# The last layer norm by halves of 128 tokens, and epsilon inside VectorE's aggregate

## The diff under test

The statistics tile grows from 6 to 9 numbers for each token group. Its last three are set once at the start to (0, 0, 128 * epsilon), by two memsets, and the aggregate now reads all nine: the variance that it writes holds epsilon already. GpSimd's addition of epsilon goes, for all eight norms of a core; its power reads the variance straight from the aggregate's output. The last two expert pairs of chunk 1 run token half by token half, each half in a PSUM bank of its own (`ps_y` and `ps_c[0]`), and the very last norm takes the first half after its last matmul: statistics, aggregate, power, normalizing and store are one each for a half. TensorE gets 26 fillers instead of 24 ahead of the transpose of chunk 0's third norm. No other order changes.

```diff
--- before.py
+++ after.py
@@ -168,9 +168,8 @@
         xin = hm.rearrange("p a b -> p (a b)")[:, 0:NT * (TAPS - 1 + L)].rearrange("p (t l) -> p t l", t=NT)
         acc = y2[:, 0:L]
         res = xn
-        stats = sb("stats", [P, 4, NCH, NJ, 6])
+        stats = sb("stats", [P, 4, NCH, NJ, 9])
         mv = sb("mv", [P, 4, NCH, NJ, 2])
-        ve = sb("ve", [P, 4, NCH, NJ])
         rstd = sb("rstd", [P, 4, NCH, NJ])
 
 
@@ -199,7 +198,6 @@
 
         ln_steps = [sem(f"ln_steps{k}") for k in range(4)]
         ln_var = [sem(f"ln_var{k}") for k in range(4)]
-        ln_eps = [sem(f"ln_eps{k}") for k in range(4)]
         ln_rstd = [sem(f"ln_rstd{k}") for k in range(4)]
         ln_done = [sem(f"ln_done{k}") for k in range(4)]
         turned = [sem(f"turned{k}") for k in range(4)]
@@ -216,7 +214,7 @@
         w_first, dA_ready, dA_stored, w_ready, scanned, read_out, y_summed, chained = (
             sem("w_first"), sem("dA_ready"), sem("dA_stored"), sem("w_ready"), sem("scanned"), sem("read_out"),
             sem("y_summed"), sem("chained"))
-        ring_clean = sem("ring_clean")
+        ring_clean, eps_set = sem("ring_clean"), sem("eps_set")
 
         y2_ready, out_done, x1_ready, hT_ready, xs_ready = (
             sem("y2_ready"), sem("out_done"), sem("x1_ready"), sem("hT_ready"), sem("xs_ready"))
@@ -308,6 +306,10 @@
             def store(c):
                 sp.wait_ge(res_ready, c + 1)
                 sp.dma_start(out[c, :, :].rearrange("(j p) d -> p j d", p=P), res[:, c, :, :]).then_inc(stored, DMA)
+
+            def store_half(j):
+                sp.wait_ge(res_ready, 2 + j)
+                sp.dma_start(out[1, blk(j), :], res[:, 1, j, :]).then_inc(stored, DMA)
 
             for c in range(NCH):
                 sp.dma_start(xf[:, c, :, :], x[c, :, :].rearrange("(j p) d -> p j d", p=P)).then_inc(x_loaded[c], DMA)
@@ -331,9 +333,10 @@
                     sp.dma_start(wout_sb[:, :, :], wout.rearrange("(t p) n -> p t n", p=P)).then_inc(tailw_loaded, DMA)
                     sp.dma_start(w1_sb[:, :], w1).then_inc(tailw_loaded, DMA)
                     sp.dma_start(w2_sb[:, :, :], w2.rearrange("(k p) n -> p k n", p=P)).then_inc(tailw_loaded, DMA)
-            for c in range(NCH):
-                store(c)
-            sp.wait_ge(stored, DMA * NCH)
+            store(0)
+            for j in range(NJ):
+                store_half(j)
+            sp.wait_ge(stored, DMA * (1 + NJ))
 
         @block.tensor
         def _(pe):
@@ -526,17 +529,18 @@
                 pe.wait_ge(hm_ready, PAIRS + p + 1)
                 e, half = divmod(p, 2)
                 pe.wait_ge(wd_loaded[e], DMA)
-                for i in range(2):
-                    for j in range(NJ):
-                        last = mm(dst[:, blk(j)], hm[:, p % 2, i * L + j * P:i * L + (j + 1) * P],
-                                  w_down[:, e, blk(2 * half + i)], start=(p == PAIRS - 2 and i == 0 and j == 0),
-                                  stop=(p == PAIRS - 1 and i == 1 and j == NJ - 1))
-                last.then_inc(down_done, 1)
+                for j in range(NJ):
+                    for i in range(2):
+                        last = mm(dst[j][:, blk(j)], hm[:, p % 2, i * L + j * P:i * L + (j + 1) * P],
+                                  w_down[:, e, blk(2 * half + i)], start=(p == PAIRS - 2 and i == 0),
+                                  stop=(p == PAIRS - 1 and i == 1))
+                    if p == PAIRS - 1 or j == NJ - 1:
+                        last.then_inc(down_done, 1)
 
             def add_turned(dst):
                 pe.wait_ge(yT_ready, NCH)
                 for j in range(NJ):
-                    mm(dst[:, blk(j)], yT[:, blk(j)], ident[:, :], start=False, stop=False)
+                    mm(dst[j][:, blk(j)], yT[:, blk(j)], ident[:, :], start=False, stop=False)
 
             def turn4(dst):
                 pe.wait_ge(yT_ready, 1)
@@ -624,7 +628,7 @@
             ffn1(0, 3, ps_m)
             for f in range(1, FFT):
                 ffn2(0, f, ps_y)
-            wake(24, ps_m)
+            wake(26, ps_m)
             turn23(2, 0, ps_e[2])
             beside(-7, -6)
             wake(3, ps_m)
@@ -637,9 +641,9 @@
                 if 2 <= g < SPLITS.stop + 2:
                     down(*divmod(g - 2, PAIRS))
                 beside(g + 0.6, g + 1)
-            down_turned(PAIRS - 2, ps_y)
-            add_turned(ps_y)
-            down_turned(PAIRS - 1, ps_y)
+            down_turned(PAIRS - 2, (ps_y, ps_c[0]))
+            add_turned((ps_y, ps_c[0]))
+            down_turned(PAIRS - 1, (ps_y, ps_c[0]))
 
         @block.scalar
         def _(act):
@@ -866,8 +870,10 @@
 
             def ln_stats(k, c, src):
                 for j in range(NJ):
-                    last = nc.vector.bn_stats(stats[:, k, c, j, :], src[:, blk(j)])
+                    last = nc.vector.bn_stats(stats[:, k, c, j, 0:6], src[:, blk(j)])
                 last.then_inc(ln_steps[k], 1)
+                if k == 0 and c == 0:
+                    dve.wait_ge(eps_set, 2)
                 dve.wait_ge(ln_steps[k], c + 1)
                 for j in range(NJ):
                     last = nc.vector.bn_aggr(mv[:, k, c, j, :], stats[:, k, c, j, :])
@@ -1017,16 +1023,27 @@
                 tt(hm_lo[:, g % 2, :], hm[:, g % 2, :], hm_hi[:, g % 2, :].bitcast(F32), ALU.subtract).then_inc(hm_lo_ready, 1)
 
             def norm4(c, src):
-                if c == 0:
-                    dve.wait_ge(turned[3], 1)
-                else:
-                    dve.wait_ge(down_done, NCH * PAIRS)
+                dve.wait_ge(turned[3], 1)
                 ln_stats(3, c, src[:, 0:L])
 
             def norm4_end(c, src):
                 ln_norm(3, c, res[:, c, :, :], src[:, 0:L]).then_inc(res_ready, 1)
 
+            def last_norm(j, src):
+                dve.wait_ge(down_done, NCH * PAIRS + j)
+                nc.vector.bn_stats(stats[:, 3, 1, j, 0:6], src[:, blk(j)]).then_inc(ln_steps[3], 1)
+                dve.wait_ge(ln_steps[3], 2 + j)
+                nc.vector.bn_aggr(mv[:, 3, 1, j, :], stats[:, 3, 1, j, :]).then_inc(ln_var[3], 1)
+
+            def last_norm_end(j, src):
+                dve.wait_ge(ln_rstd[3], 2 + j)
+                ts(res[:, 1, j, :], src[:, blk(j)], mv[:, 3, 1, j, 0:1], rstd[:, 3, 1, j:j + 1],
+                   ALU.subtract, ALU.mult).then_inc(res_ready, 1)
+
             nc.vector.memset(idle[:, :], 0.0).then_inc(zeroed, 1)
+            counts = stats.rearrange("p k c j s -> p (k c j) s")
+            nc.vector.memset(counts[:, :, 6:8], 0.0).then_inc(eps_set, 1)
+            nc.vector.memset(counts[:, :, 8:9], DM * EPS).then_inc(eps_set, 1)
             nc.vector.memset(xnT[:, :, 0:TAPS - 1], 0.0).then_inc(zeroed, 1)
             nc.vector.memset(xin[:, :, 0:TAPS - 1], 0.0).then_inc(zeroed, 1)
             nc.vector.memset(dA[:, :, :, 0:1], 0.0).then_inc(zeroed, 1)
@@ -1103,8 +1120,10 @@
                 if g - 1 in SPLITS:
                     hm_low(g - 1)
                 beside(g, g + 1)
-            norm4(1, ps_y)
-            norm4_end(1, ps_y)
+            for j in range(NJ):
+                last_norm(j, (ps_y, ps_c[0])[j])
+            for j in range(NJ):
+                last_norm_end(j, (ps_y, ps_c[0])[j])
 
         @block.gpsimd
         def _(pool):
@@ -1112,9 +1131,7 @@
 
             def rsqrt(k, c):
                 pool.wait_ge(ln_var[k], c + 1)
-                nc.gpsimd.tensor_scalar(ve[:, k, c, :], mv[:, k, c, :, 1], EPS, None, ALU.add).then_inc(ln_eps[k], 1)
-                pool.wait_ge(ln_eps[k], c + 1)
-                tt(rstd[:, k, c, :], ve[:, k, c, :], minus_half[:, :], ALU.pow).then_inc(ln_rstd[k], 1)
+                tt(rstd[:, k, c, :], mv[:, k, c, :, 1], minus_half[:, :], ALU.pow).then_inc(ln_rstd[k], 1)
 
             def dbx(g):
                 c, q = g // NS, g // 2
@@ -1198,7 +1215,9 @@
 
             beside(-99, 99)
             rsqrt(3, 0)
-            rsqrt(3, 1)
+            for j in range(NJ):
+                pool.wait_ge(ln_var[3], 2 + j)
+                tt(rstd[:, 3, 1, j:j + 1], mv[:, 3, 1, j, 1:2], minus_half[:, j:j + 1], ALU.pow).then_inc(ln_rstd[3], 1)
 
 
 def kernel(L0_attn_x, L0_attn_in_proj_w, L0_attn_conv_w, L0_attn_conv_b, L0_attn_x_proj_w, L0_attn_dt_proj_w,
```

## The program it belongs to

```python
def _layernorm(x, axis=-1, eps=1e-05):
    m = jnp.mean(x, axis=axis, keepdims=True)
    v = jnp.var(x, axis=axis, keepdims=True)
    return (x - m) / jnp.sqrt(v + eps)

# one Mamba block with its feed-forward part, on x of (16, 256, 128)
def _L0_attn_ref(x, ...):
    x = x + _mamba(_layernorm(x, ln1_g, ln1_b), in_proj_w, conv_w, conv_b, x_proj_w, dt_proj_w, dt_proj_b, A_log, D, out_proj_w)
    h = _layernorm(x, ln2_g, ln2_b)
    f = jax.nn.relu(h @ ffn_w1.T + ffn_b1) @ ffn_w2.T + ffn_b2
    return x + f

def _mamba(...):       # D_INNER 256, D_STATE 16, D_CONV 4
    ...                # in-projection, causal convolution, silu, dt, B and C
    dA = jnp.exp(dt[..., None] * A)
    dBx = dt[..., None] * Bmat[:, :, None, :] * xc[..., None]
    def step(h, inp):
        dA_t, dBx_t, C_t = inp
        h = dA_t * h + dBx_t
        return (h, jnp.einsum('bdn,bn->bd', h, C_t))
    ...
    return ((y + D * xc) * silu(z)) @ out_proj_w.T

# 8 experts, all of them summed for every token; FFN 512
def expert_step(acc, w):
    wg, wu, wd = w
    h = jax.nn.silu(x @ wg) * (x @ wu)
    return (acc + h @ wd, None)

x = _layernorm(x + _L0_attn_ref(x, ...), axis=-1)
x = _layernorm(x + _L0_ffn_ref(x, Wg, Wu, Wd), axis=-1)
```

## The kernel as it stood

| | before |
|---|---|
| measured times, three executions | 154.97, 166.77, 166.8 us |
| profiled execution's own time | 155.91 us |
| its span, slowest core (core 3) | 154.1 us |
| spans of the other cores | 151.4 to 153.4 us |
| mean granted TensorE clock, core 3 / others | 0.989 / 0.996 to 0.999 |
| TensorE matmuls busy | 140.9 us (91%) x936 |
| VectorE, ScalarE, GpSimd busy | 108.6, 100.9, 93.9 us |
| chain that ended last, by engine | TensorE 70%, VectorE 10%, DMA 6%, GpSimd 6%, issue 4% |

### One profiled run, no edit

How to read it: one execution, slowest core, us unless ns; L and a number is a source line. 1 busy time by engine, 2 the same in 40 slices (tenths; PEclk the granted TensorE clock), 3 DMA queues, 4 the chain that set the end, 5 groups by cost and what they waited for, 6 DMA issues and landing times.

```text
span 154.1 us, 2793 instructions; the slowest of 8 cores (151.4 to 154.1 us)
## 1 busy us (share of the span) xinstructions
PE 140.9 (91%) x936; PEld 119.1 (77%) x936; DVE 108.6 (70%) x194; ACT 100.9 (65%) x195; POOL 93.9 (61%) x90
## 2 busy tenths in 40 slices
PE   7797789839999999999999999999999999999970
PEld 5575557524555988799999985889899999999960
DVE  1296896999899895799988985440675566656731
ACT  5787999987799979984466490136456556575400
POOL 4220547999999999899999999935333003031001
PEclk9999999995999999999999999999999999999999
DMA  4694878755587523745400000000000000000011
GB/s 119 174 282 126 111 124 280 148 122 145 138 160 168 170 56 95 168 150 151 121 0 2 6 0 0 0 0 4 0 0 0 4 0 0 0 4 0 0 36 34
DMA packets 11506, 11.94 MB, mean 77 GB/s; under 512 B 1213, under 2 KB 7397, under 8 KB 11493
## 3 DMA queue, kind: packets, MB, share of 16 engines
q1 hardware_dynamic: 11205, 11.68, 30.6%
q10 hardware_dynamic: 288, 0.09, 0.3%
HBM read 11.45 MB, written 0.33 MB: 76 GB/s over the span
## 4 chain that ended last, share of the span: by engine, by line
PE 70%; DVE 10%; DMA 6%; POOL 6%; issue 4%; ACT 1%; POOLq 1%; DVEq 0%
PE ps_y L427 7%; PE ps_f L520 7%; PE ps_d L477 6%; PE ps_d L481 6%; PE ps_d L478 6%; DMA b_rep<-bc_dram 5%; PE ps_c L481 3%; PE ps_c L477 3%; PE ps_c L478 3%; PE ps_f L518 2%; PE ps_f L516 2%; PE ps_f L517 2%; POOL slots L1133 2%; PE ps_y L440 2%; PE ps_y L350 2%
## 5 line engine op out<-in xcount | busy, mean ns | idle before, releaser
L1133 POOL TENSOR_TENSOR slots<-u,b_rep 128x512 f32<-128x512 f32 x31 | 39.2, 1296 | 11.0 <-DVE b_rep L944 7.4
L951 DVE TENSOR_TENSOR_SCAN slots<-ps_d,slots 128x512 f32<-128x512 f32 (+1 forms) x33 | 38.4, 1180 | 2.9 <-POOL slots L1133 2.4
L1164 POOL TENSOR_TENSOR wd_lo<-w_down,wd_hi 128x512 fp32r<-128x512 f32 x8 | 10.8, 1353 | 24.0 <-ACT wd_hi L746 24.0
L477 PE MATMUL ps_d<-x_hi,w_lo 128*128 128x256 f32 x84 | 24.8, 296 | 0.0
L752 ACT ACTIVATE sg<-ps_d 128x512 f32<-128x512 f32 x21 | 12.5, 596 | 18.3 <-PE ps_d L481 18.3
L481 PE MATMUL ps_d<-x_lo,w_hi 128*128 128x256 f32 x84 | 23.4, 279 | 0.0
L478 PE MATMUL ps_d<-x_hi,w_hi 128*128 128x256 f32 x84 | 23.4, 278 | 0.0
L1011 DVE TENSOR_TENSOR hm<-sg,ps_d 128x512 f32<-128x512 f32 x21 | 14.3, 679 | 8.9 <-PE ps_d L481 7.2
L1158 POOL TENSOR_TENSOR w_lo<-w_stage,w_hi 128x1024 fp32r<-128x1024 f32 x8 | 19.1, 2384 | 0.0
L427 PE MATMUL ps_y<-slots,ident 128*128 128x512 f32 x30 | 16.7, 658 | 1.3 <-DVE slots L960 1.3
L960 DVE TENSOR_TENSOR slots<-slots,ps_c 128x512 f32<-128x512 f32 x25 | 16.1, 671 | 0.8 <-PE ps_c L401 0.8
(11 more groups left out here) (175 smaller groups left out, 336.1 us busy)
## 6 DMA issues: line engine op xcount, KB each, us to landing
b_rep<-bc_dram SPq DMA_DIRECT2D x14, 256.0 KB, 6.5
w_stage<-wg SPq DMA_DIRECT2D x8, 256.0 KB, 2.9
w_stage<-wu SPq DMA_DIRECT2D x8, 256.0 KB, 3.6
w_down<-wd SPq DMA_DIRECT2D x8, 256.0 KB, 6.7
w_sb<-w SPq DMA_DIRECT2D x2, 256.0 KB, 5.8
xf<-x SPq DMA_DIRECT2D x2, 128.0 KB, 4.1
win_sb<-win SPq DMA_DIRECT2D x1, 256.0 KB, 3.7
out<-xn SPq DMA_DIRECT2D x2, 128.0 KB, 1.9
```

The costliest lines, as they stand in the source:

```text
L477: mm(dst[:, tile(i)], w_lo[:, e, part, f], x_hi[:, c, :], start=True, stop=False)
L951: nc.vector.tensor_tensor_scan(slot(g)[:, at], decay(g)[:, at], slot(g)[:, at], 0.0, ALU.mult, ALU.add).then_inc(scanned, 1)
L1133: tt(both(slot(g)), both(u[:, c, :]), twice(b_rep[:, q % B_RING, tile(g % 2)]), ALU.mult).then_inc(w_ready, 1)
```

## Forecast, written ahead of the run

TensorE was taken to bound most of the span, untouched by the change; 0.7 us at the end plus 0.1, 0.4 and 0.15 us at norms, less 0.1 us, made about 1.2 us off 155.4 us: 154.2 us, range 153.2 to 155.3 us.

## Timing with the edit

Change in run time: -1.5%.

The changed kernel takes 152.3 us (median of 10 executions, 152.04 to 154.02). The ratio to the kernel before is 0.9851, 95% interval 0.9811 to 0.9892, which is about 2.3 us off the 154.74 us that is the median of the kernel before. The forecast of 154.2 us, range 153.2 to 155.3 us, was too slow.

The account below looks back on a forecast made before the run.

Parts of the forecast that it names:

- The norms on the way: Norms before the last: each loses 0.31 us latency, but only part where TensorE waits shortens the time; forecast 0.55 us.
- Chunk 1's two norms: Middle of the kernel: TensorE waited 1.1 us in all at three norms, so these two may give back 0.4 us.
- Chunk 0's third norm: TensorE waited only 0.19 us behind its fillers and two more fillers cost 0.22 us; about 0.1 us is left.
- the first norm of all: Start of the kernel: on the chain, but a following DMA of B may swallow the gain; 0.15 us.
- A longer aggregate: VectorE's aggregate over more statistics in the norms: takes back 0.1 us.
- The end: Serial stretch after the last matmul: halves and no epsilon addition save 0.8 us, counted as 0.7 us with two stores.
- A power of one column: Last norm, by halves: taken to cost about as much as a power of two columns, 0.71 us.
- the stores: End of chunk 1: last store half as large but its latency stays; two stores may add a little, 0.1 us.
- The start level: Time the gain is taken off: 155.4 us, the middle of lowest measured 154.97 us and profiled 155.91 us.
- The ways to a slower kernel: Low granted clock shifted into TensorE's work, or end stores queuing: 156.5 us; chance 0.03 for slower by over 2%.

## Looking back

### Why the prediction missed the gain

The prediction named the right places and had the right sign, but it forecast 1.2 us where the change gives 2.3 to 2.4 us, and it counted from a level that was too high.

- **Main cause of the outcome.** The larger part is the epsilon in the aggregate. GpSimd's addition took 0.22 us, 0.31 us with its gap, in every norm, and behind five of the eight norms VectorE stood waiting for the power (4.5 us in all on core 6), TensorE behind it. With only epsilon moved into the aggregate the kernel took 154.82 us where the kernel before took 156.1 us on the same chip, ratio 0.9915 (0.9887 to 0.9944). With only the last norm and its store cut in halves it took 155.56 us, ratio 0.9959 (0.9938 to 0.9979). Both together: 0.9851 (0.9811 to 0.9892). By stages the gain is 1.25 us in the norms on the way and 1.2 us behind the last gate matmul. Of the latter about 0.3 us is the addition, 0.3 us the halves of the norm and 0.3 us the smaller last store, each by itself, and the rest comes only with the addition gone and the halves together.
- **The norms on the way: forecast 0.55 us, measured 1.25 us.** This step failed. The forecast priced them by TensorE's waits in a window from 60 to 112 us of one core, and chunk 0's second norm lies ahead of that window, at 50 to 54 us, so it was not counted at all. From its first statistics to those of the third norm it took 9.3 us before and 9.0 us after (medians of 8 cores). Fillers stand there, but TensorE waited 0.25 us behind them. GpSimd itself comes late to this norm: it finishes two products of the scan before the addition. The timelines of GpSimd and TensorE before (core 6) show both:

```profile
49.31 2.56 POOL L1133 TENSOR_TENSOR slots<-u,b_rep 128x512 f32<-128x512 f32 x2
51.78 0.28 POOL L1115 TENSOR_SCALAR ve<-mv 128x2 f32<-128x2 f32 x1
52.15 0.71 POOL L1117 TENSOR_TENSOR rstd<-ve,minus_half 128x2 f32<-128x2 f32 x1
```

```profile
51.41 2.02 PE L350 MATMUL ps_f<-idle 128*128 128x256 bf16 x17
53.67 0.44 PE L344 MATMUL ps_d<-ident,xn 128*128 128x128 f32 x2 [0.25 <-DVE xn L879]
```

  After the change (core 0) the power follows GpSimd's earlier work at once and TensorE goes from its fillers to the transpose; from the first filler to the transpose it is 1.89 us, and was 2.26 us:

```profile
49.53 2.51 POOL L1150 TENSOR_TENSOR slots<-u,b_rep 128x512 f32<-128x512 f32 x2
51.99 0.71 POOL L1134 TENSOR_TENSOR rstd<-mv,minus_half 128x2 f32<-128x2 f32 x1
```

```profile
51.63 2.02 PE L353 MATMUL ps_f<-idle 128*128 128x256 bf16 x17
53.52 0.44 PE L347 MATMUL ps_d<-ident,xn 128*128 128x128 f32 x2
```

  This gain depends on how late GpSimd is. With only the halves put in, so that the addition was still there, the same stretch took 8.8 to 8.9 us on the three cores where the addition began at most 1.5 us after the first statistics, and 9.1 to 9.3 us on the five where it began later.

- **Chunk 1's two norms: forecast 0.4 us, measured 0.55 us** (8.8 to 8.5 us for the stage with its second norm, 37.2 to 36.95 us for the stage with its third). Mechanism right, size low. VectorE's wait ahead of normalizing in chunk 1's third norm shows the whole addition gone, before (core 6) and after (core 0):

```profile
108.88 0.60 DVE L879 TENSOR_SCALAR xn<-x,mv,rstd 128x128 f32<-128x128 f32 x2 [0.64 <-POOL rstd L1117]
```

```profile
107.89 0.60 DVE L885 TENSOR_SCALAR xn<-x,mv,rstd 128x128 f32<-128x128 f32 x2 [0.33 <-POOL rstd L1134]
```

- **Chunk 0's third norm and the first norm of all: forecast 0.1 and 0.15 us, measured 0.13 us from filler to transpose (0.2 us by the stage) and 0.2 us.** About right. The two added fillers give nothing: with 24 instead of 26 in the changed kernel the stage was the same, and the transpose came 0.08 us sooner after the first filler.
- **A longer aggregate: forecast a cost of 0.1 us.** Wrong. Two aggregates took 0.26 to 0.27 us with nine numbers and 0.25 us with six.
- **The end: forecast 0.7 us, measured 1.2 us** (8.4 to 7.2 us behind the last gate matmul). This step was sized wrong too, in two terms. A power of one column was taken to cost as much as one of two, 0.71 us, but takes 0.55 us, and two of them stand in the chain; from the last matmul to the last normalizing operation it is 0.97 us less than before, not 0.8 us. The view of the tile that takes the powers, changed kernel (min/median/max ns):

```profile
L1134 POOL TENSOR_TENSOR rstd<-mv,minus_half x7: 693/702/725, 4.9 to 139.3; 128x2 f32<-128x2 f32 x7
L1220 POOL TENSOR_TENSOR rstd<-mv,minus_half x2: 550/552/554, 146.9 to 147.4; 128x1 f32<-128x1 f32 x2
```

  And the stores were forecast to cost 0.1 us, where two stores of 64 KB give about 0.3 us: with one store of 128 KB put back the end took 7.4 to 7.6 us instead of 7.2 us. The Trainium skill, "DMA: Bandwidth & Descriptors", section "Anatomy of one DMA — SWDGE (gpsimd) path", gives about 2.0 us fixed plus the bytes at 436 GB/s, fitted on DMAs issued by GpSimd. An estimate by that page is 2.15 us for 64 KB and 2.30 us for 128 KB; these stores are issued by SyncE, and from the last normalizing operation to the end of the span the traces show 1.99 us with the half store last and 2.27 us with the whole one (medians of 8 cores). The sums are near the page's, but the half store is worth 0.28 us and not 0.15 us, so the split into a fixed part and a part by size is not borne out here.
- **The start level.** The forecast took its 1.2 us off 155.4 us, the middle of 154.97 us and a profiled 155.91 us. The median of the kernel before is 154.74 us. Of the 1.9 us between 154.2 and 152.3 us, about 0.7 us is this and 1.2 us the gain that was missed: 0.7 us in the norms on the way and 0.5 us at the end. The profiled execution was long in chunk 0's scans, 37.7 us on its slowest core where another core took 34.8 us, and from 36 to 38 us of that core's span the granted clock was 0.50, the lower of its two levels (1.2 of 2.4 GHz).
- **The ways to a slower kernel** did not come: the mean granted clock is 0.995 to 1.000 in the profiled execution, and the two stores did not hold each other up.

### What to carry to other kernels

A short operation between two engines costs its time and its gap wherever someone waits for the result; fold it into an operation that runs anyway (here a constant third triple of the aggregate, 0.01 to 0.02 us more, against 0.31 us less in each norm). Price it by all the waits of the span behind such results, on more than one core, and not by a window that leaves some of them out; fillers in front of a wait do not mean that the wait is covered. When a last serial stage is cut in halves, look for the engine that then works for both halves in a row, since everything on it counts twice: here, at the end, dropping the addition and cutting in halves gave 0.35 us more together than the sum of what each gave alone.

### What the runs showed of the hardware

- GpSimd's power is not flat in the number of columns: 0.70 to 0.71 us for two and 0.55 to 0.57 us for one (medians), while its addition of a constant took 0.22 to 0.23 us for either.
- VectorE's aggregate took 0.20 us on nine numbers and 0.18 us on six, for 128 tokens, when it ran alone.
- The kernel before had a mean granted clock of 0.989 to 0.999 in its profiled execution and of 0.972 to 0.991 on the chip where the parts of the change were timed. In the two kernels profiled there the granted clock was 0.92 to 0.96 from 63 to 97 us, where it was 1.00 in the profiled executions of the kernels before and after, and the stage in which TensorE does chunk 0's experts took 36.2 us instead of 34.6 us, while the stages with a norm and the addition kept their length (8.8 us and 37.1 to 37.2 us in chunk 1).
- With one store of 128 KB last, the span ended 2.27 us after the last normalizing operation; with two stores of 64 KB it ended 1.99 us after it.
